# Layer 1's node normalisation spread over TensorE, ScalarE and the update's loop, and layer 3's comparisons from PSUM, in a four-layer graph network

## The edit

Layer 1: the sums over nodes are made by TensorE, with a matrix of ones, straight from BT, group by group inside the update's loop (two groups behind it), accumulating four blocks of columns in PSUM; a short reduction adds the four. Centring goes in groups of four blocks; ScalarE squares each group into CT, and TensorE sums it in PSUM. Beta is added to X in the update's loop, and no more behind the normalisation. Layer 3: the row of counts is copied once to PSUM, and both comparisons read it there; the one-hots are turned by a transpose that writes bf16, so that all five fit one PSUM bank, and ScalarE copies them in one instruction instead of two.

```diff
+        counts3 = PS[7][:, 0:P]
+        turned3_ps = PS[6][:, 0:H * P // 2].bitcast(BF16)
 # TensorE, layer 1's update
                     last.then_inc(s_u4, 1)
-            repeat(pe, GROUPS, update, peel=2)
+                if not (isinstance(i, int) and i < 2):
+                    pe.wait_ge(s_u4c, i - 1)
+                    node_sum(PS[0], BT, i - 2)
+            def node_sum(to, of, i):
+                rows_of = of[:, 4 * i:4 * i + 4, :] if isinstance(i, int) else of[:, bass.ds(4 * i, 4), :]
+                nc.tensor.matmul(to[:, :], ones[:, :], rows_of.rearrange("p a f -> p (a f)"), start=first(i), stop=False,
+                                 skip_group_check=True)
+            def node_end(to, of):
+                nc.tensor.matmul(to[:, 0:D], ones[:, :], of[:, BLOCKS - 1, :], start=False, stop=True,
+                                 skip_group_check=True).then_inc(s_bnsum, 1)
+            repeat(pe, GROUPS, update, peel=3)
             update(GROUPS)
-            for k in range(2):
-                pe.wait_ge(s_bn, k + 1)
-                nc.tensor.matmul(PS[0][:, 0:D], ones[:, :], lnp[:, 0, :], start=True, stop=True).then_inc(s_bnsum, 1)
+            pe.wait_ge(s_bn, 1)
+            node_end(PS[0], BT)
+            def squares(i):
+                pe.wait_ge(s_squared, i + 1)
+                node_sum(PS[1], CT, i)
+            repeat(pe, GROUPS - 1, squares)
+            pe.wait_ge(s_squared, GROUPS)
+            node_end(PS[1], CT)
 # TensorE, layer 3
-                    last = nc.tensor.matmul(PS[6 + q // 4][:, q % 4 * P:q % 4 * P + P], onehotb[:, u % 2 * H + q, :],
-                                            identb[:, :], start=True, stop=True)
+                    last = nc.tensor.transpose(turned3_ps[:, q * P:q * P + P], onehotb[:, u % 2 * H + q, :], identb[:, :])
 # ScalarE
-            act.wait_ge(s_bn, 3)
+            def squares(i):
+                act.wait_ge(s_centred, i + 1)
+                at = bass.ds(4 * i, 4)
+                nc.scalar.activation(CT[:, at, :], BT[:, at, :], ACT.Square).then_inc(s_squared, 1)
+            repeat(act, GROUPS - 1, squares)
+            act.wait_ge(s_centred, GROUPS)
+            nc.scalar.activation(CT[:, BLOCKS - 1, :], BT[:, BLOCKS - 1, :], ACT.Square).then_inc(s_squared, 1)
+            act.wait_ge(s_bn, 2)
             nc.scalar.activation(lnp[:, 1, :], lnp[:, 1, :], ACT.Sqrt).then_inc(s_bnsd, 1)
...
-                last = nc.scalar.activation(to[:, 0:512], PS[6][:, :], ACT.Copy)
-                if MINE3[u] > 4:
-                    last = nc.scalar.activation(to[:, 512:640], PS[7][:, 0:P], ACT.Copy)
-                last.then_inc(s_turned3, 1)
+                n_turned = MINE3[u] * P
+                nc.scalar.activation(to[:, 0:n_turned], turned3_ps[:, 0:n_turned], ACT.Copy).then_inc(s_turned3, 1)
 # VectorE, layer 1's update (between the softplus and terms(i + 1))
+                    own = X[:, bass.ds(4 * i, 4), :]
+                    done(v.tensor_tensor(own, own, over(be1, 4), ALU.add))
 # VectorE, normalisation
-            def node_mean(A, order):
-                step(v.tensor_scalar(A[:, BLOCKS - 1, :], A[:, BLOCKS - 1, :], real, None, ALU.mult))
-                v.tensor_reduce(lnp[:, 0, :], A[:, 0:BLOCKS, :].rearrange("p b f -> p f b"), AX, ALU.add).then_inc(s_bn, 1)
+            def node_mean(of, order):
                 dve.wait_ge(s_bnsum, order)
-            node_mean(BT, 1)
-            step(v.tensor_scalar(lnp[:, 2, :], PS[0][:, 0:D], 1.0 / N, None, ALU.mult))
-            step(v.tensor_tensor(BT[:, :, :], BT[:, :, :], over(lnp[:, 2, :], NB), ALU.subtract))
-            step(v.tensor_tensor(CT[:, :, :], BT[:, :, :], BT[:, :, :], ALU.mult))
-            node_mean(CT, 2)
-            v.tensor_scalar(lnp[:, 1, :], PS[0][:, 0:D], 1.0 / N, EPS, ALU.mult, ALU.add).then_inc(s_bn, 1)
+                step(v.tensor_reduce(lnp[:, order, :], of[:, :].rearrange("p (a f) -> p f a", a=4), AX, ALU.add))
+            v.tensor_scalar(BT[:, BLOCKS - 1, :], BT[:, BLOCKS - 1, :], real, None, ALU.mult).then_inc(s_bn, 1)
+            node_mean(PS[0], 1)
+            step(v.tensor_scalar(lnp[:, 0, :], lnp[:, 1, :], 1.0 / N, None, ALU.mult))
+            def centre(i):
+                at = bass.ds(4 * i, 4)
+                v.tensor_tensor(BT[:, at, :], BT[:, at, :], over(lnp[:, 0, :], 4), ALU.subtract).then_inc(s_centred, 1)
+            repeat(dve, GROUPS - 1, centre)
+            step(v.tensor_tensor(BT[:, BLOCKS - 1, :], BT[:, BLOCKS - 1, :], lnp[:, 0, :], ALU.subtract))
+            v.tensor_scalar(BT[:, BLOCKS - 1, :], BT[:, BLOCKS - 1, :], real, None, ALU.mult).then_inc(s_centred, 1)
+            node_mean(PS[1], 2)
+            v.tensor_scalar(lnp[:, 1, :], lnp[:, 2, :], 1.0 / N, EPS, ALU.mult, ALU.add).then_inc(s_bn, 1)
             dve.wait_ge(s_bnsd, 1)
             step(v.reciprocal(lnp[:, 1, :], lnp[:, 1, :]))
             step(v.tensor_tensor(lnp[:, 1, :], lnp[:, 1, :], g1, ALU.mult))
             step(v.tensor_tensor(BT[:, :, :], BT[:, :, :], over(lnp[:, 1, :], NB), ALU.mult))
-            step(v.tensor_tensor(BT[:, :, :], BT[:, :, :], over(be1, NB), ALU.add))
             step(v.tensor_tensor(X[:, :, :], X[:, :, :], BT[:, :, :], ALU.add))
 # VectorE, layer 3
+            v.tensor_copy(counts3, iota[:, 0:P])
...
-                v.tensor_tensor(to, iota[:, 0:P].unsqueeze(1).to_broadcast([P, w, P]),
+                v.tensor_tensor(to, counts3.unsqueeze(1).to_broadcast([P, w, P]),
...
-                step(v.tensor_tensor(hi_oh[:, 0:w, :], iota[:, 0:NB].unsqueeze(1).to_broadcast([P, w, NB]),
+                step(v.tensor_tensor(hi_oh[:, 0:w, :], counts3[:, 0:NB].unsqueeze(1).to_broadcast([P, w, NB]),
```

More of the change, by code:

```diff
@@ L204, in gnn_kernel @@
         PS = [ctx.enter_context(nc.psum_tensor(f"PS{k}", [P, 512], F32)) for k in range(8)]
-        counts0, counts2 = PS[7][:, 0:P], PS[4][:, 0:P]
+        counts0, counts2, counts3 = PS[7][:, 0:P], PS[4][:, 0:P], PS[7][:, 0:P]
+        turned3_ps = PS[6][:, 0:H * P // 2].bitcast(BF16)
         tpos_late = PS[6][:, 0:R * BLOCKS].rearrange("p (t h) -> p t h", h=BLOCKS)
@@ L378, in gnn_kernel @@
         s_bn, s_bnsum, s_bnsd = sem("s_bn"), sem("s_bnsum"), sem("s_bnsd")
+        s_centred, s_squared = sem("s_centred"), sem("s_squared")
         s_score2, s_score2c = sem("s_score2"), sem("s_score2c")
```

## The program it belongs to

```python
h = jnp.maximum(_layernorm(x, axis=-1), 0.0)
x = x + L1(h, ...)          # layer 1
...
    messages = softplus(concat(h[row], h[col], edge_attr) @ W1 + b1) @ W2 + b2
    aggregated = segment_sum(messages, row, num_segments=N)
    updated = softplus(concat(h, aggregated) @ U1 + ub1) @ U2 + ub2
    mu = jnp.mean(updated, axis=0)               # over the nodes
    var = jnp.var(updated, axis=0)
    return (updated - mu) * rsqrt(var + EPS) * gamma + beta
...
x = x + L3(h, ...)          # layer 3: attention over edges, 4 heads
    alpha = (h[row] . a_i) + (h[col] . a_j)      # per edge and head: two node scores are fetched
    alpha = where(alpha >= 0, alpha, 0.2 * alpha)
    ...                                          # softmax over the edges of col, weighted segment sum
```

## The kernel as it stood

| | |
|---|---|
| median of 3 runs | 5229.5 us (5221.4 to 5231.23) |
| profiled execution, its own time | 5222.65 us |
| its span in the profile | 5220.8 us |
| busy: VectorE, GpSimd, TensorE, ScalarE | 3040.1, 3511.0, 2872.9, 1402.0 us |
| layer 1's normalisation in the trace | 3306.5 to 3369.0 us |
| VectorE busy between 3306 and 3366 us | 56.98 of 60.00 us, granted TensorE clock 0.50 |
| layer 3's picking loop in the trace | 4659 to 5072 us |
| there, 4860 to 4960 us | VectorE busy 91.42, GpSimd 78.44 of 100.00 us |

### Profiler output for the unedited kernel

The page is one execution under the profiler, slowest core; times in us unless marked ns, Lnnn a source line. Parts: engine busy times, 40 slices in busy tenths (PEclk is TensorE's granted clock), DMA queues, the critical chain, the costliest instruction groups (busy, mean ns, idle before and its releaser), DMA issues.

```text
span 5220.8 us, 89010 instructions
## 1 busy us (share of the span) xinstructions
PE 2872.9 (55%) x17829; PEld 2415.3 (46%) x17830; DVE 3040.1 (58%) x8966; ACT 1402.0 (27%) x3758; POOL 3511.0 (67%) x4307
## 2 busy tenths in 40 slices
PE   5655545541566666666677776255555555345540
PEld 1444444430366666666567676234444444334430
DVE  6755555558522222222577776756666666648995
ACT  1000000000322222222477775143333333331110
POOL 1677777771077777777788884047777777457763
PEclk6766666665798888888899998665555555568785
DMA  2111111110033333333333331022222222210001
GB/s 66 40 51 52 52 52 52 52 52 14 6 100 99 100 99 100 99 100 99 81 84 85 84 85 39 4 64 52 52 52 52 52 53 52 32 30 3 3 3 38
DMA packets 361935, 298.03 MB, mean 57 GB/s; under 512 B 82916, under 2 KB 320180, under 8 KB 361510
## 3 DMA queue, kind: packets, MB, share of 16 engines
q0 software_dynamic: 92960, 164.77, 12.3%
q1 hardware_dynamic: 264836, 131.56, 9.9%
q10 hardware_dynamic: 4098, 1.25, 0.1%
HBM read 230.88 MB, written 69.68 MB: 58 GB/s over the span
## 4 chain that ended last, share of the span: by engine, by line
POOL 36%; issue 26%; PE 16%; DVE 9%; DMA 6%; ACT 3%; POOLq 2%; DVEq 1%; SPq 1%; ACTq 0%
POOL mrow L541 11%; POOL rows L541 11%; DMA messages<-mrow,pidx 6%; POOL messages L577 5%; POOL edge L644 5%; PE PS L895 4%; PE PS L907 4%; PE PS L882 2%; POOL idxs L517 1%; PE PS L805 1%; POOL mrow L652 1%; ACT turned L1184 1%; PE PS L681 1%; DVE mrow L1404 1%; POOL pidx L517 1%
## 5 line engine op out<-in xcount | busy, mean ns | idle before, releaser
L577 POOL DMA_INDIRECT messages<-mrow,pidx x830 | 816.0, 983 | 331.6 <-issue 249.5
L541 POOL DMA_INDIRECT rows<-table,idxs x840 | 805.8, 959 | 257.7 <-issue 203.5
L541 POOL DMA_INDIRECT mrow<-table,idxs x830 | 794.9, 958 | 229.3 <-issue 202.4
L828 PE MATMUL PS<-ident,onehot 128*128 128x128 f32 x830 | 234.0, 315 | 380.1 <-DVE onehot L1479 370.3
L1612 DVE TENSOR_SCALAR mrow<-pay 128x10 f32 (+1 forms) x166 | 27.3, 164 | 710.0 <-DMA messages<-mrow,pidx 710.0
L1471 DVE TENSOR_TENSOR ACC<-ACC,PS 128x129 f32 x830 | 240.2, 289 | 334.2 <-PE PS L731 232.0
L1479 DVE TENSOR_TENSOR onehot<-PS,dst_rel 128x640 f32<-128x640 f32 x474 | 387.4, 817 | 11.5
L644 POOL DMA_INDIRECT edge<-table,idxs x306 | 294.2, 961 | 86.6 <-issue 77.6
L895 PE MATMUL PS<-Hn,turned 128*128 x1680 | 233.5, 287 | 163.6 <-ACT turned L1184 163.6
L828 PEld LDWEIGHTS PS<-ident,onehot 128*128 128x128 f32 x830 | 130.7, 157 | 409.9 <-DVE onehot L1479 201.0
L731 PE MATMUL PS<-rows,onehot 128*128 128x129 f32 x840 | 171.5, 375 | 232.4 <-DMA rows<-table,idxs 163.1
(11 more groups left out here) (464 smaller groups left out, 8561.1 us busy)
## 6 DMA issues: line engine op xcount, KB each, us to landing
edge<-in_edge_attr_dram SPq DMA_DIRECT2D x830, 64.0 KB
rows<-messages SPq DMA_DIRECT2D x280, 66.0 KB
mrow<-messages SPq DMA_DIRECT2D x280, 66.0 KB, 1.9
pay<-messages SPq DMA_DIRECT2D x280, 66.0 KB, 1.9
rows<-table,idxs POOLq DMA_INDIRECT x840
mrow<-table,idxs POOLq DMA_INDIRECT x830
messages<-mrow,pidx POOLq DMA_INDIRECT x830
edge<-table,idxs POOLq DMA_INDIRECT x306, 2.3
```

The costliest lines, as they stand in the source:

```text
L541: nc.gpsimd.indirect_dma_start(rings[h // 2][:, j % R, 0:width], None, table[:, :], bass.IndirectOffsetOnAxis(idxs[:, j:j + 1], 0)).then_i ...
L577: nc.gpsimd.indirect_dma_start(messages[:, :], bass.IndirectOffsetOnAxis(pidx[:, j:j + 1], 0), mrow[:, j, :], None, bounds_check=E - 1, oo ...
L828: nc.tensor.transpose(turn_ps(q)[:, 0:P], onehot[:, h * H + q, :], ident[:, :])
```

## Forecast, written ahead of the run

The prediction took layer 1's normalisation as bound by VectorE alone. A gain of 26 us there, less 2 us in the update's loop, plus 3 us in layer 3, made 27 us, so 5203 us, between 5189 and 5217 us.

## On the chip

Faster: a run takes 1.0% less time than it did.

The kernel takes 5172.31 us (median; 5172.28 to 5174.19) against 5226.16 us before: a ratio of 0.9898, with a 95% interval of 0.9881 to 0.9915. By these medians it is faster by about 54 us; thirteen later runs of the kernel before have a median of 5221.55 us (5217.84 to 5226.14), which makes the gain 49 us.

The account below looks back on a forecast made before the run.

Parts of the forecast that it names:

- The forecast of 26 us for this stage: Layer 1's normalisation: 35.4 us taken off VectorE's chain, less 7.4 us for trailing sums and 2 us, a net gain of 26 us.
- centring with the trailing sums at 14.5 us: Layer 1's normalisation: TensorE's sums trail VectorE's centring in pieces to about 14.5 us, 7.4 us more than centring alone.
- Its price for a sum, 1.2 us: Layer 1's normalisation: one TensorE product of 512 columns takes 1.2 us, loading its weights once.
- a row of 1.91 us: TensorE's four products of 128 columns, 1.91 us at a granted clock of 0.77; one product of 512 should need less.
- Its 2 us for short reductions and latencies: Layer 1's normalisation: two short reductions from PSUM, 0.69 us each, and first latencies add 2 us.
- I charge 2 us: Update's loop: node sums and the beta addition run in idle time, charged as a 2 us loss for thirteen groups.
- its wait of 0.81 us: Update's loop: VectorE still waits 0.81 us before the late groups' first addition; adding beta takes about 0.6 us.
- Layer 3's comparison gains little by itself ... I take 3 us off: Layer 3's loop: comparison 817 ns from PSUM, 824 ns from SBUF; fewer SBUF reads may shorten GpSimd's work, 3 us gain.
- The strongest way to the other side: Half-clock sums in normalisation and update's loop, PSUM reads slowing layer 3's 102 units by 0.1 us each: 30 us returned, 5233 us.

## Review

### Why the prediction was wrong: right in the normalisation, wrong in two stages it thought small

- **Main cause of the gain: 28.4 of the 48.4 us of span come from layer 1's normalisation.** From the last step of the update to the first of layer 2 it went from 67.2 to 38.8 us. VectorE was the only busy engine for nearly all of this stage (56.98 of 60.00 us), and the change took two reductions of 10.62 us, a square of 7.09 us and an addition of 7.09 us, 35.4 us, off its chain. The run with the first row of sums made behind the update's loop shows what making them inside it is worth to this stage: the twelve products took 13.35 us of TensorE there and the stage was 12.8 us longer. The forecast of 26 us for this stage held: it put centring with the trailing sums at 14.5 us, and they took 15.25 us (from 3299.71 to 3314.96 us). Its price for a sum, 1.2 us, came out at 1.13 us, but as a mean of two levels and by some luck: the sums took 13.59 us, two records of 0.85 us a group at first and of 0.43 us later, as the granted clock went from 0.50 until 3307 us, its lower level of 1.2 GHz, to 0.99 behind that, its higher one of 2.4 GHz. The forecast had scaled it from a row of 1.91 us at "a granted clock of 0.77"; 0.77 is the mean of the whole loop, and over that row (3299.25 to 3301.16 us) the clock was 0.50. Its 2 us for short reductions and latencies came to nothing: the short reductions stand where the kernel before waited twice, 0.89 us each, for TensorE's sum over the lanes. Some 0.8 us more came from the last group's way from the maximum-and-add to BT (4.04 us before, 3.29 us after), where the clock was higher.

- **"I charge 2 us" for the update's loop: wrong in sign. The loop gained 6.8 us.** The forecast charged 2 us for the node sums and beta, to be done in idle time. The step that failed counted the added products as work to be hidden and held their effect on the clock at nothing. Hidden they were: at a clock of 1.00 a group takes 5.50 us without them (3288.03 to 3293.53 us before) and 5.52 us with them. But before, TensorE stood at a mean granted clock of 0.77 in the loop, and its products of four blocks, two steps of every group's chain, took up to 1.92 us each; after, the clock is 0.63 in the first two groups and 1.00 from 3235.6 us on, and there they take 1.06 to 1.12 us. A middle group went from 6.63 us (3263.31 to 3269.94 us before, at 0.76) to 5.52 us. It is the clock and not the order of work: twelve products of unused data, added to the kernel before with nothing but one group more ahead of the hardware loop, raised the clock to 0.93 and shortened the loop from 78.3 to 69.9 us, the whole kernel by 7.4 us; the kernel after without its sums in the loop, which has that group too, fell to 0.74 and needed 82.9 us. The added products kept the clock up rather than lifting it: between 3234 and 3239 us it stood at 1.00 in the kernel before and in the one without the sums in the loop, and fell to 0.72 between 3239 and 3245 us, where it stood at 1.00 in both kernels with the products. The trace of before held the warning: the late group of 5.50 us ran at the higher level, where earlier ones took 6.63 us, and the forecast took its wait of 0.81 us from there. The Trainium skill ("TensorE: Matmul & The Clock Gate", Part 1: The HAM clock gate) says that "the default state is throttled, and activity releases the throttle"; these three runs agree, with 0.77 and 0.74 without the added products and 0.93 with them.

- **"Layer 3's comparison gains little by itself ... I take 3 us off": the loop gained 13.1 us.** The comparison's own time was read rightly (817 ns from PSUM, 824 ns from SBUF), and the guess that fewer SBUF reads may shorten GpSimd's work was right; the step that failed is its size, 3 us taken without a row behind it, where the loop gained more than four times that. The forecast looked at how long VectorE's instruction takes and not at what GpSimd waits for beside it. GpSimd's gathers and the small copies that stage their indices were a chain that waited for no other engine in this loop, and the copies took 193 to 707 ns for 6 numbers per lane. In the timeline of the kernel before:

```profile
4862.22 0.82 DVE L1981 TENSOR_TENSOR onehot<-iota,CT 128x640 bf16<-128x640 f32 x1
4862.38 0.70 POOL L625 COPY idxs<-payS 128x6 int32 x1
4862.95 0.37 DVE L1990 TENSOR_TENSOR CT<-iota,CT 128x208 f32<-128x208 f32 x1
...
4870.39 0.42 DVE L1990 TENSOR_TENSOR CT<-iota,CT 128x260 f32<-128x260 f32 x1
4870.46 0.40 POOL L625 COPY idxs<-payS 128x6 int32 x1
```

  Both copies start while a comparison with two SBUF operands runs, and end as that comparison ends: at 4863.08 and 4863.04 us, at 4870.86 and 4870.81 us. With the counts in PSUM every copy takes 192 to 206 ns, and no gather more than 973 ns where the longest took 1559 ns. All gathers and copies of the run (shortest, median and longest in ns, first and last start), before and after:

```profile
L644 POOL DMA_INDIRECT edge<-table,idxs x306: 940/945/1559, 4667.6 to 5066.2; - x153
...
L625 POOL COPY idxs<-payS x52: 193/325/707, 4666.6 to 5065.9; 128x6 int32 x48, 128x6 int32<-128x6 int32 x4
```

```profile
L646 POOL DMA_INDIRECT edge<-table,idxs x306: 940/944/973, 4632.1 to 5017.3; - x153
...
L627 POOL COPY idxs<-payS x52: 192/194/206, 4631.1 to 5017.0; 128x6 int32 x48, 128x6 int32<-128x6 int32 x4
```

  From first to last gather it was 398.6 us before and 385.2 us after, 13.4 us less. With only the comparisons' counts put back to SBUF, GpSimd's copies (20.0 against 10.2 us) and gathers (296.5 against 290.2 us) were together 16.1 us longer, and so was the loop, 405.1 against 389.0 us; the kernel took 5188.51 us. The other half of the edit, transposes in bf16 and one copy on ScalarE, was still in that run and did not hold the gain; what it is worth beside counts in PSUM was not measured. The Trainium skill ("SBUF — State Buffer", Who interferes with whom) states this very rule: "A DVE instruction with two SBUF inputs contends with a GpSimd instruction that reads SBUF". The copies agree, with 0.19 us alone and up to 0.71 us beside a comparison. That GpSimd set the pace before is a reading of the traces: its gathers never waited for VectorE there, while after the change six of them did (1.8 us), and the loop's length followed GpSimd's in both directions.

- **The strongest way to the other side did not come.** It wanted sums at half clock, 1.9 us a group, in the normalisation and outside the idle time of the update's loop, and slower reads from PSUM, for 5233 us. In the normalisation only the first three or four groups of sums ran at half clock, 1.7 us each; in the loop they fitted into idle time; and the longest comparison took 826 ns from PSUM and 885 ns from SBUF.

In sum, 28.4 of a forecast 26 us, 6.8 us gained where 2 us of loss were forecast, and 13.1 us for 3 us: 48.3 us in place of 27. Of the 21.3 us that the forecast missed, 10.1 lie in layer 3's loop, 8.8 in the update's loop and 2.4 in the normalisation.

### To carry to other kernels

Where a loop's chain goes through TensorE at a granted clock below 1, price added TensorE work in its idle gaps with the clock in mind: look in the same trace for iterations that already ran at the higher clock, and compare their period. Where GpSimd's chain waits for no other engine, look at the spread of its small instructions (193 to 707 ns for the same copy) before pricing a change of VectorE's operands by VectorE's own time; an operand moved to PSUM can pay on the other engine. And a chain of full-size passes on one engine, between two stages that all wait for it, pays what the taken passes last less what trails behind their replacement: here 35.4 us were taken and the stage gained 28.4 us.

### What was not expected of the hardware

Twelve unused products of 512 columns, about 1 us of TensorE each, shortened the update's loop by 8.4 us through the clock, and the kernel by 7.4 us (a ratio of 0.9985, with a 95% interval of 0.9976 to 0.9995). Beside comparisons on VectorE that read two SBUF operands, GpSimd's copy of 6 numbers per lane took up to 0.71 us instead of 0.19 us, and gathers up to 1.56 us, where none was longer than 0.97 us with one operand in PSUM.
